# Delta rule: 16x16 blocks inverted on GpSimd through DRAM, output projection between the last level products

### Which function is being tuned?

```python
q = l2norm(causal_conv_silu(x @ Wq)) * SCALE; k = l2norm(causal_conv_silu(x @ Wk)); v = causal_conv_silu(x @ Wv)
g = -exp(A_log) * softplus(x @ Wfa @ Wfb + dt_bias);  beta = sigmoid(x @ Wb)
def step(S, inp):                                  # 512 time steps, S is 128x128
    qt, kt, vt, gt, bt = inp
    S = S * jnp.exp(gt)[..., None]
    vd = (vt - jnp.einsum('bhkv,bhk->bhv', S, kt)) * bt[..., None]
    S = S + kt[..., None] * vd[:, :, None, :]
    return (S, jnp.einsum('bhkv,bhk->bhv', S, qt))
o = o * lax.rsqrt(mean(o * o, -1) + EPS) * o_norm_w * jax.nn.sigmoid(x @ Wga @ Wgb)
return o.reshape(b, t, D) @ Wo
```

### Which lines change?

The nine products on `L_small` go. `L_small` is stored to DRAM as a whole; its 8 x 4 diagonal blocks are gathered from there so that each 16x16 block lies in one partition, 64 blocks of two units in 64 partitions. GpSimd inverts them all at once (blocks of 2, 4, 8 and 16 in turn, by broadcast multiplies and adds). The inverses go to the diagonals of a second DRAM tensor, and from it `X` is loaded as a whole. The inversion of the large part becomes a stage of its own, one pass later, so that the pipeline has four stages; buffers between the stages grow from two to three copies. The gate projection moves with it to the new stage. The output projection moves from slot 18 to slot 23 and its addition from 21 to 25.

```diff
-        SQUARE_SLOT, NORM_SLOT, LN_SLOT, EXP_SLOT, GATED_SLOT, OUT_SLOT, ADD_SLOT = 12, 13, 14, 14, 17, 18, 21
+        SOLVE_SLOT = 5
+        SQUARE_SLOT, NORM_SLOT, LN_SLOT, EXP_SLOT, GATED_SLOT, OUT_SLOT, ADD_SLOT = 12, 13, 14, 14, 17, 23, 25
...
-        steps = [(2, "LT", "L_small", None, COPY_A, 0, 0),
-                 (4, "L2", "LT", "L_small", COPY_A, 1, 0),
-                 (4, "L2T", "L_small", "LT", COPY_V, 1, 0),
-                 (7, "W", "L2T", "W", ADD, 2, 1),
-                 (7, "L4", "L2T", "L2", COPY_A, 2, 1),
-                 (7, "L4T", "L2", "L2T", COPY_V, 2, 2),
-                 (8, "W", "L4T", "W", ADD, 3, 3),
-                 (8, "L8T", "L4", "L4T", COPY_A, 3, 3),
-                 (10, "W", "L8T", "W", ADD, 4, 4),
-                 (13, "WT", "W", None, COPY_A, 4, 5),
...
+        steps = [(13, "WT", "W", None, COPY_A, 0, 0),
+                 (15, "R", "WT", "L_large", COPY_A, 1, 0),
...
+        def diagonal(flat_dram):
+            pitch = SMALL * CHUNKS * CHUNK + SMALL
+            rows = flat_dram[0:BLOCKS * pitch].rearrange("(n y) -> n y", y=pitch)[:, 0:SMALL * CHUNKS * CHUNK]
+            return [rows.rearrange("n (j c i) -> n j c i", c=CHUNKS, i=CHUNK)[:, :, c, 0:SMALL] for c in range(CHUNKS)]
...
+                def send_blocks(n):
+                    p = n % 2
+                    sp.wait_ge(small_ready, n + 1)
+                    sp.dma_start(square(g["small_dram"][p]), flat(L_small)).then_inc(small_stored, 16)
+                    sp.wait_ge(small_stored, 16 * (n + 1))
+                    reach(sp, blocks_solved, n // 2)
+                    for c, src in enumerate(diagonal(g["small_dram"][p])):
+                        sp.dma_start(block_rows(blocks, p, c), src).then_inc(blocks_loaded, 16)
+                def return_blocks(m):
+                    sp.wait_ge(blocks_solved, m + 1)
+                    for p in range(2):
+                        for c, to in enumerate(diagonal(g["solved_dram"][p])):
+                            sp.dma_start(to, block_rows(solved, p, c)).then_inc(solved_stored, 16)
+                    sp.wait_ge(solved_stored, 16 * 2 * CHUNKS * (m + 1))
+                    for p in range(2):
+                        reach(sp, to_state, CHUNKS * (2 * m + p - 1))
+                        sp.dma_start(flat(X[p]), square(g["solved_dram"][p])).then_inc(X_loaded[p], 16)
...
+                for i in range(N + 4):
+                    if i + 2 < N:
+                        load_unit(i + 2)
...
+                    if i % 2 == 0 and 1 <= i // 2 <= N // 2:
+                        return_blocks(i // 2 - 1)
+                    if i < N:
+                        send_blocks(i)
...
-                        pool.tensor_tensor(X[p][:], diag_mask, L_small[p][:], ALU.subtract).then_inc(state_ops_done, 1)
-                pipeline(front)
...
+                def multiply(to, left, right, s):
+                    pairs = SMALL // (2 * s)
+                    prod = products[:, 0:pairs * s * s * s].rearrange("q (b a c k) -> q b a c k", b=pairs, a=s, c=s)
+                    shape = [2 * UNIT_BLOCKS, s, s, s]
+                    for b in range(pairs):
+                        pool.tensor_tensor(prod[:, b], left[:, b].unsqueeze(2).to_broadcast(shape),
+                                           right[:, b].rearrange("q k c -> q c k").unsqueeze(1).to_broadcast(shape), ALU.mult)
+                    pool.drain()
+                    width = s
+                    while width > 2:
+                        width //= 2
+                        flat_prod = products[:, 0:pairs * s * s * s].rearrange("q (n k) -> q n k", k=s)
+                        pool.tensor_tensor(flat_prod[:, :, 0:width], flat_prod[:, :, 0:width], flat_prod[:, :, width:2 * width], ALU.add)
+                        pool.drain()
+                    pool.tensor_tensor(to, prod[:, :, :, :, 0], prod[:, :, :, :, 1], ALU.add)
+                    pool.drain()
+                def solve(m):
+                    pool.wait_ge(blocks_loaded, 16 * CHUNKS * 2 * (m + 1))
+                    reach(pool, solved_stored, 16 * CHUNKS * 2 * m)
+                    pool.tensor_scalar(blocks[:, 0:SMALL, :], blocks[:, 0:SMALL, :], -1.0, None, ALU.mult)
+                    pool.drain()
+                    pool.tensor_copy(block_part(solved, 1, 0, 1), block_part(blocks, 1, 0, 1))
+                    pool.drain()
+                    for s in (2, 4, 8):
+                        middle_part = inner[:, 0:SMALL // (2 * s) * s * s].rearrange("q (b a c) -> q b a c", a=s, c=s)
+                        multiply(middle_part, block_part(blocks, s, 0, 1), block_part(solved, s, 1, 1), s)
+                        multiply(block_part(solved, s, 0, 1), block_part(solved, s, 0, 0), middle_part, s)
+                    pool.engine_nop().then_inc(blocks_solved, 1)
+                def late(slot, n):
+                    if slot == SOLVE_SLOT and n % 2 == 0:
+                        solve(n // 2)
+                pipeline(front, middle, late)
...
+                def late(slot, n):
+                    b, h, p = where(n)
+                    if slot == GATE_SLOT:
+                        pe.wait_ge(bank_read[1], second_bank_uses(n + 2, "gate"))
+                        pe.wait_ge(wg_loaded[n % 4], 16 * (n // 4 + 1))
+                        pe.matmul(flat(proj_ps[1]), w_g[:, n % 4, :], fgT[:, b % 2, 1, :], start=True, stop=True).then_inc(gate_done, 1)
                     for i, (at, name, left, right, by, copied, added) in enumerate(steps):
                         if at == slot:
                             if i == 0:
-                                pe.wait_ge(state_ops_done, n + 1)
-                                pe.wait_ge(level_read, (NL + 1) * (n + 1))
+                                pe.wait_ge(X_loaded[p], 16 * (n // 2 + 1))
...
-                pipeline(front, middle, tail)
+                pipeline(front, middle, late, tail)
```

More of the change, by code:

```diff
@@ L1273 @@
 SMALL = 16
+BLOCKS = CHUNK // SMALL
 def delta_rule_layer(nc, g):
@@ L1376, in delta_heads @@
     KEPT = 2 * GROUP
-    OUT_LAG = 3
+    UNIT_BLOCKS = CHUNKS * BLOCKS
     with Scope(nc, "delta_rule") as sc:
@@ L1388, in delta_heads @@
         w_qkv = [sc.sb(f"w_qkv{j}", [P, 3, DT, K]) for j in range(2)]
-        w_fg = [sc.sb(f"w_fg{j}", [P, 2, K]) for j in range(2)]
-        w_o = sc.sb("w_o", [P, KEPT, D])
+        w_f = [sc.sb(f"w_f{j}", [P, K]) for j in range(2)]
+        w_g = sc.sb("w_g", [P, 4, K])
+        w_o = sc.sb("w_o", [P, GROUP, D])
         inv_beta = [sc.sb(f"inv_beta{j}", [P, S]) for j in range(2)]
         level_mask = sc.sb("level_mask", [P, NL, CHUNK // 2], BF16)
-        diag_mask = g["ident"][:].unsqueeze(1).to_broadcast([P, CHUNKS, P])
         diag_bits = g["ident"][:].bitcast(U32).unsqueeze(1).to_broadcast([P, CHUNKS, P])
@@ L1397, in delta_heads @@
         v = [sc.sb(f"v{j}", [P, S]) for j in range(2)]
-        q_square = sc.sb("q_square", [P, 3, S])
+        q_square = sc.sb("q_square", [P, 4, S])
         k_square = sc.sb("k_square", [P, S])
@@ L1409, in delta_heads @@
         k_state = k_square
[L1411 to L1414, removed]
+        v_rows = [sc.sb(f"v_rows{j}", [P, CHUNKS, K]) for j in range(3)]
+        gate = [sc.sb(f"gate{j}", [P, S]) for j in range(2)]
+        QT = [sc.sb(f"QT{j}", [P, CHUNKS, CHUNK]) for j in range(3)]
+        L_small = sc.sb("L_small", [P, CHUNKS, CHUNK])
         L_large = [sc.sb(f"L_large{j}", [P, CHUNKS, CHUNK]) for j in range(2)]
-        qk_state = [sc.sb(f"qk_state{j}", [P, 2, S]) for j in range(2)]
-        k_rows = [sc.sb(f"k_rows{j}", [P, CHUNKS, K]) for j in range(2)]
-        decay_end = [sc.sb(f"decay_end{j}", [P, CHUNKS]) for j in range(2)]
+        qk_state = [sc.sb(f"qk_state{j}", [P, 2, S]) for j in range(3)]
+        k_rows = [sc.sb(f"k_rows{j}", [P, CHUNKS, K]) for j in range(3)]
+        decay_end = [sc.sb(f"decay_end{j}", [P, CHUNKS]) for j in range(4)]
         X = [sc.sb(f"X{j}", [P, CHUNKS, CHUNK]) for j in range(2)]
-        inv = {name: sc.sb(name, [P, CHUNKS, CHUNK]) for name in
-               ("LT", "L2", "L2T", "L4", "L4T", "L8T", "WT")}
-        inv.update(R=inv["L2"], RT=inv["L2T"], R2=inv["L4"], R2T=inv["L4T"], R4T=inv["LT"])
+        blocks = sc.sb("blocks", [2 * UNIT_BLOCKS, SMALL + 1, SMALL])
+        solved = sc.sb("solved", [2 * UNIT_BLOCKS, SMALL + 1, SMALL])
+        products = sc.sb("products", [2 * UNIT_BLOCKS, SMALL // 2 * SMALL // 2 * SMALL // 2])
+        inner = sc.sb("inner", [2 * UNIT_BLOCKS, SMALL // 2 * SMALL // 2])
+        inv = {name: sc.sb(name, [P, CHUNKS, CHUNK]) for name in ("WT", "R", "RT", "R2", "R2T")}
+        inv["R4T"] = inv["R"]
         state = sc.sb("state", [P, 2, K])
@@ L1443, in delta_heads @@
         beta_loaded = [sc.sem(f"beta_loaded{j}") for j in range(2)]
-        wo_loaded = [sc.sem(f"wo_loaded{j}") for j in range(KEPT)]
         proj_done = sc.sem("proj_done")
+        gate_done = sc.sem("gate_done")
+        k_turned = sc.sem("k_turned")
```

(117 more changed lines are left out.)

86 lines of the change are left out of this document (43 added, 43 removed).

### Where does the old version spend its time?

One profiled execution on the slowest core, in us unless ns is written; L12 is line 12 of the kernel. 1 busy time (PEld: TensorE's weight loads), 2 busy tenths in 40 slices (PEclk: granted clock), 3 DMA queues, 4 the chain that ended last, 5 costly groups with the idle time before them and its releaser, 6 DMA issues. The chain is left out here.

```text
span 6915.1 us, 91344 instructions
## 1 busy us (share of the span) xinstructions
PE 5668.5 (82%) x29317; PEld 3875.2 (56%) x29317; DVE 4276.0 (62%) x7058; ACT 2762.2 (40%) x5087; POOL 1762.9 (25%) x1756
## 2 busy tenths in 40 slices
PE   4889338996788888888888888888888777999946
PEld 3656225563466666666666666666666534555523
DVE  4777663223377777777667677767776445666566
ACT  4555111110244444444444444444444224666512
POOL 2556000202133333333333333333333141000100
PEclk8999659998799999999999999999999898999978
DMA  1011004344200001000001100000000021111110
GB/s 53 25 25 25 18 18 185 125 153 142 86 28 26 26 26 35 26 26 26 26 26 40 29 24 28 26 26 24 27 26 22 1 75 61 44 43 43 34 50 24
DMA packets 261461, 307.07 MB, mean 44 GB/s; under 512 B 27840, under 2 KB 180928, under 8 KB 259808
## 3 DMA queue, kind: packets, MB, share of 16 engines
q1 hardware_dynamic: 247120, 248.43, 11.8%
q0 software_dynamic: 13984, 54.01, 2.2%
HBM read 245.88 MB, written 56.49 MB: 44 GB/s over the span
## 5 line engine op out<-in xcount | busy, mean ns | idle before, releaser
L1647 POOL TENSOR_TENSOR delta_rule_suffix<-delta_rule_suffix,delta_rule_prefix 128x256 f32<-128x256 f32 x448 | 496.2, 1108 | 1780.3 <-ACT delta_rule_prefix L1703 1174.8
L1956 PE MATMUL delta_rule_level<-delta_rule_qk_second,delta_rule_k_first 128*128 128x128 f32 x3072 | 427.1, 283 | 142.8 <-DVE delta_rule_L_large L1768 126.0
L1956 PEld LDWEIGHTS delta_rule_level<-delta_rule_qk_second,delta_rule_k_first 128*128 128x128 f32 x3072 | 385.6, 195 | 193.9 <-DVE delta_rule_qk_second L1776 142.0
L2398 PE MATMUL attend_out_ps<-attend_probsT,attend_v_head 128*128 128x512 f32 x1024 | 481.5, 593 | 0.0
L1929 PE MATMUL delta_rule_proj<-delta_rule_hT,delta_rule_w_qkv 128*128 128x512 f32 x1024 | 474.4, 607 | 0.0
L1638 POOL TENSOR_TENSOR delta_rule_k_first<-delta_rule_qk,delta_rule_suffix 128x256 f32<-128x256 f32 x384 | 306.4, 798 | 627.8 <-PE delta_rule_level L1944 494.4
L2425 DVE TENSOR_REDUCE attend_top<-attend_scores 128x1 f32<-128x512 f32 x512 | 328.5, 684 | 159.2 <-PE attend_scores L2380 159.1
L472 DVE TENSOR_TENSOR_SCAN scan_hs<-scan_decay,scan_inp 128x512 f32<-128x512 f32 x256 | 307.9, 1216 | 189.6 <-PE scan_inp L534 91.3
L309 POOL TENSOR_TENSOR scan_hc<-scan_hs,scan_c_rows 128x512 f32<-128x512 f32 x256 | 333.1, 1308 | 272.5 <-DVE scan_hs L472 253.3
L1864 DVE TENSOR_TENSOR delta_rule_X<-delta_rule_X,delta_rule_inv 128x512 f32<-128x512 f32 x384 | 262.3, 683 | 199.8 <-PE delta_rule_inv L1985 199.8
L1776 DVE TENSOR_TENSOR delta_rule_qk_second<-delta_rule_qk,delta_rule_prefix 128x512 f32<-128x512 f32 x448 | 339.9, 759 | 48.8 <-issue 14.0
(11 more groups left out here) (466 smaller groups left out, 12893.7 us busy)
## 6 DMA issues: line engine op xcount, KB each, us to landing
moe_w_d<-in_w_down SPq DMA_DIRECT2D x39, 512.0 KB, 4.3
scan_c_rows<-bc_dram SPq DMA_DIRECT2D x64, 256.0 KB, 3.7
delta_rule_w_qkv<-in_kda_wq SPq DMA_DIRECT2D x64, 256.0 KB
delta_rule_w_qkv<-in_kda_wk SPq DMA_DIRECT2D x64, 256.0 KB
delta_rule_w_qkv<-in_kda_wv SPq DMA_DIRECT2D x64, 256.0 KB
delta_rule_inv_beta<-beta_dram SPq DMA_DIRECT2D x64, 256.0 KB
delta_rule_w_o<-in_kda_wo SPq DMA_DIRECT2D x64, 256.0 KB, 4.5
parts_dram<-qkv_parts POOLq DMA_DIRECT2D x24, 512.0 KB, 6.1
```

Source lines behind the costliest of these rows:

```text
L1647: pool.tensor_tensor(first, first, whole_second, ALU.mult).then_inc(suffix_done, 1)
L1956: last = pe.matmul(level_ps[(i + 1) % 2][:, c, :], left, qk_second[:, i % 2, :, c * CHUNK // 2:(c + 1) * CHUNK // 2], start=True, stop=True)
L2398: last = pe.matmul(out_ps[:], v_head[:, j, i, :], probsT[:, j % 2, i, :], start=(j == 0 and i == 0), stop=(j == H - 1 and i == TPB - 1))
```

### What were the times without the change?

| | before |
|---|---|
| median of 3 runs | 6926.31 us (6921.14 to 6929.72) |
| profiled execution, its own time | 6916.92 us |
| its span in the profile | 6915.1 us |
| mean granted TensorE clock | 0.935 |
| PE busy / weight loads | 5668.5 / 3875.2 us |
| DVE / ACT / POOL busy | 4276.0 / 2762.2 / 1762.9 us |

### What did the forecast say?

It took units of some 56.5 us, TensorE busy 1297 of 1500 us, the first part left to a ScalarE and VectorE chain. 64 x (6 + 2 - 2) - 25 = 360 us, leaned to 390: 6535 us, range 6370 to 6730.

### What happened to the run time?

New time over old: 0.9673, so faster.

The changed kernel takes 6696.36 us (median of 4 runs, 6693.45 to 6700.29) against 6926.35 us (also of 4): ratio 0.9673, 95% interval 0.9661 to 0.9685, so 230 us less. It lies inside the range, on the forecast side, with 59% of the forecast gain (391 us). The profiled execution took 6693.45 us.

The account below looks back on a forecast made before the run.

Parts of the forecast that it names:

- about 23 us, 6 saved: First part of a unit (projections, norms, inversion), about 29 us: without nine products a ScalarE and VectorE chain of about 23 remains.
- up to 2 us: Output products moved into TensorE's wait for L_large, which costs 126.0 us over the run: up to 2 us more saved.
- 2 us a unit charged for its late arrival: X arrives some 29 us into every other unit, a little after TensorE wants it: 2 us a unit on average.
- The solve: Block inversion on GpSimd, one per two units, 28 instructions: 12 us, with overheads perhaps 14.
- the 11 us estimated: Way back of the inverses from GpSimd: two DMAs in series at about 4 us and a row of small ones.
- The strongest way to slower: Tiny strided GpSimd instructions: solve 35 us, TensorE stops over 20 us every second unit, about 7000 us; slower 0.12.
- The extra pass: The pipeline gets one more pass, costing 25 us in all.
- The leaning to 390: Gain raised from the summed 360 us to 390, leaning on an earlier X.

### Why was the prediction right in direction and its gain 160 us too high?

**The main cause.** The kernel became 230 us faster, and 391 were forecast. TensorE lost some 7.6 us of work in each of 64 passes, but the freed time became idle time, and the idle time brought TensorE's granted clock down. ScalarE copies vd (the corrected values that the recurrence needs next) of the third chunk only behind a table load, two exponentials and a tap of the v convolution. TensorE idles 3.15 us for it, and its granted clock then is 0.50 instead of 1.00 for 6.9 and 10.3 us in the two passes looked at, over the rest of the recurrence and the first level products. With 18 unread products in these gaps the clock stayed at 1.00 and the kernel took 6540.64 us: the low clock costs 152 us (differences between two changed kernels are taken from their ratios to the kernel before, measured beside each). With that copy issued ahead of the table load instead, and one VectorE instruction earlier, the kernel took 6629.09 us, 64 us less, although another wait brought the low clock back. With all of the removed TensorE work put back as unread products, the kernel took 6689.30 us, the same as the changed one.

The two parts of a pass show how these add up. The first part runs from the first projection to the first level product, the second from there to the next pass; means over the passes of the steady stretch (3400 to 4900 us before, 3100 to 4600 us in the others), in us:

| kernel | first part | second part |
|---|---|---|
| before | 29.5 | 27.0 |
| changed | 26.4 | 25.9 |
| changed, output projection in its old slot | 26.7 | 28.2 |
| changed, removed TensorE work back, unread | 27.5 | 24.7 |
| changed, 18 unread products in the gaps | 25.1 | 24.8 |

Taking the TensorE work away saves 1.1 us of the first part (27.5 to 26.4), and the low clock that follows adds 1.2 us to the second (24.7 to 25.9). So the 230 us are there even with TensorE doing as much as before. Most of them hang on the moved output projection: with it back in its old slot the kernel took 6848.34 us, 159 us more, nearly all of it in the second part. Without that move the inversion on GpSimd, the larger part of the change, is worth only 69 us, the extra pass included (6917.07 to 6848.34): it saves 2.8 us of the first part and makes the second 1.2 us longer than before. The move alone, on the kernel before, was not run, so this split holds only for the order in which it was taken. Nor was it tested what shortens the first part by 2.0 us (29.5 to 27.5) with TensorE's work unchanged: ScalarE and VectorE have fewer copies to make, and passes no longer begin at half rate.

The Trainium skill, page "TensorE: Matmul & The Clock Gate", section "HAM oscillation — how this bites in real kernels", describes that pattern for DMA waits between bursts of matmuls: each wait throttles the engine, and each next burst starts at half rate. The trace agrees, here for a wait on ScalarE: the granted clock is 0.50 from 4077.0 to 4083.9, behind three microseconds with busy shares of 0.06, 0.00 and 0.03 and one with 0.91.

**The step that failed: "about 23 us, 6 saved" for the first part.** The forecast had that part at 29 us and, with 7.6 us of TensorE work gone, at 23. It came to 26.3 us in the pass shown, so 2.6 saved, and 3.1 on the mean. There are two errors in it. First, the chain through ScalarE and VectorE was under-measured: with the clock held at 1.00 the part still took 25.0 us, not 23. The copy of vd came 22.1 us after the pass's first projection before (4008.56 to 4030.61) and 20.3 us after it with the change; all that work less on TensorE moved it by under 2 us, because it stands behind ScalarE's own norm work. From the table load ahead of the logarithm to the copy that stretch is 5.57 us in both kernels, first before, then after:

```profile
4025.04 1.28 ACT L1695 ACT_TABLE_LOAD   x1
...
4030.61 0.26 ACT L1736 ACTIVATE delta_rule_vd<-delta_rule_seq 128x128 f32<-128x128 f32 x1
```

```profile
4070.09 1.28 ACT L1792 ACT_TABLE_LOAD   x1
...
4075.66 0.26 ACT L1841 ACTIVATE delta_rule_vd<-delta_rule_seq 128x128 f32<-128x128 f32 x1
```

That row could be read in the trace of before: vd was late there too, but TensorE then had inversion products to do. Second, the forecast had no term for the clock, which was at 0.98 before; its fall costs 2.4 us a pass, part of it behind the first part, where the first level product takes 1.91 instead of 1.06 us.

The Trainium skill, page "ScalarE: Activation LUTs", section "What ACT_TABLE_LOAD costs", gives about 1283 ns for a table load; the load ahead of the exponentials that hold back vd took 1.28 us here. The further 1380 ns that the section counts for a drain at each switch do not show: the load began right at the end of the activation ahead of it, and the exponential 1.30 us after the load.

**The output projection: "up to 2 us" for its move into the wait for L_large, measured 2.5.** Putting it back brought that wait again, 2.2 us a pass, and the granted clock of the steady stretch fell from 0.93 to 0.91. So the move also took away some time at the low clock: the first projection of a pass has a median of 595 ns with the move and 701 ns without it.

**X from GpSimd: 2 us a unit charged for its late arrival, measured nothing.** The solve took 14.1 us (4003.49 to 4017.58), as forecast. The way back was a little shorter than the 11 us estimated: the first of the two loads of X was issued at 4023.89, such loads land in 2.7 us (median), and TensorE comes to it at 4033.68.

```profile
4003.49 0.85 POOL L1741 TENSOR_SCALAR delta_rule_blocks<-delta_rule_blocks 64x256 f32<-64x256 f32 x1
...
4017.29 0.29 POOL L1735 TENSOR_TENSOR delta_rule_solved<-delta_rule_products 64x64 f32<-64x64 f32 x1
...
4023.89 5.37 SPq L1636 DMA_DIRECT2D delta_rule_X<-solved_dram  x2
...
4033.68 0.14 PEld L2103 LDWEIGHTS delta_rule_inv<-main_ident,delta_rule_X 128*128 128x128 f32 x1 [0.24 <-issue]
```

Over the whole run TensorE's weight loads waited 8.3 us for X. Without the solve the kernel took 6690.96 us, no difference. The strongest way to slower, a solve of 35 us, did not come.

**The extra pass: "25 us", measured 40,** from the last pass's start to the end (1548.0 to 1588.2 us).

**The sum again.** Forecast 64 x (6 + 2 - 2) - 25 = 360. Measured: 63 x (56.03 - 51.84) - 40 = 224, about the difference of the two spans (223.3). Corrected term by term it is 64 x (3.9 for the first part at full clock + 2.5 for the projection - 0 for X - 2.4 for the clock) - 40 = 216 us. The terms were measured one at a time and need not add up exactly. The leaning to 390, because X might come earlier, was in the right place for X and outweighed by the clock. That the time still lies within the range is in part luck: the 2 us a pass charged for X, which did not come, make up for most of the 2.4 us that the clock took.

### What carries over to other kernels?

Work taken from the busiest engine is worth only what the next chain leaves: look for the instruction of another engine that already came late and was hidden behind that work, here a small copy in an in-order queue behind a table load and two exponentials. If the engine that becomes idle is TensorE, price the products behind the gap at both levels of the clock, since the idle time can cost twice. Unread products in the gap are a quick test of that cost. Moving useful work into a wait, as the output projection here (159 us), fills a gap without adding any work.

### What did the runs show of the hardware that was not expected?

More TensorE work made the kernel faster: 12 unread products a pass took 64 us off, 18 took 152 us off, and some 7.6 us a pass of them left the time as it was. A wait can cost more than its own length: where the gap of 3.15 us and the shorter ones behind it were filled, vd came no earlier, and still a pass took 2.4 us less, since what followed ran at full rate. Where that gap alone was filled, and the ones of about 1 us and less behind it were not, the fall came later in the same pass (granted clock of the steady stretch 0.97); with those filled too it was 1.00.
